# Sums of wi's rows by 64-row matmuls into two banks, with an ACT copy ahead of the DVE additions

**Profile.** The page is one execution under the profiler, slowest core; times in us unless marked ns, Lnnn a source line. Parts: engine busy times, 40 slices in busy tenths (PEclk is TensorE's granted clock), DMA queues, the critical chain, the costliest instruction groups (busy, mean ns, idle before and its releaser), DMA issues.

```text
span 106.8 us, 2457 instructions; the slowest of 8 cores (105.1 to 106.8 us)
## 1 busy us (share of the span) xinstructions
PE 98.4 (92%) x941; PEld 87.3 (82%) x941; DVE 67.3 (63%) x188; ACT 42.5 (40%) x79; POOL 38.6 (36%) x83
## 2 busy tenths in 40 slices
PE   4959999899697999899999999999999999999990
PEld 3639867565466999698799989997999999999990
DVE  4435699997889999934389269425467294227311
ACT  4100768478669137326433063273332203242200
POOL 6472609992009549999000500050001910000000
PEclk9999999999999999999999999999999999999999
DMA  1899999720000000000001100001001000001111
GB/s 22 219 253 361 279 244 293 244 72 3 6 0 3 0 3 6 0 0 0 6 0 49 49 0 0 6 0 55 0 0 52 0 6 0 0 0 61 37 52 52
DMA packets 3020, 6.50 MB, mean 61 GB/s; under 512 B 336, under 2 KB 1360, under 8 KB 2880
## 3 DMA queue, kind: packets, MB, share of 16 engines
q1 hardware_dynamic: 3008, 6.34, 20.1%
HBM read 5.29 MB, written 1.05 MB: 59 GB/s over the span
## 4 chain that ended last, share of the span: by engine, by line
PE 65%; DVE 17%; DMA 5%; POOL 5%; issue 4%; ACT 1%; SPq 0%; DVEq 0%; POOLq 0%
PE ps L837 8%; PE ps L839 7%; PE ps L838 7%; PE ps L813 6%; DMA kb_raw<-kbundle 5%; PE ps L815 5%; PE ps L814 5%; PE ps L720 4%; PE ps L730 3%; PE ps L822 3%; PE ps L756 3%; PE ps L644 3%; POOL wo L388 2%; DVE nm L1087 2%; PE ps L767 2%
## 5 line engine op out<-in xcount | busy, mean ns | idle before, releaser
L837 PE MATMUL ps<-wo,hh 128*128 128x256 f32 x64 | 19.0, 297 | 0.5 <-POOL wo L388 0.4
L813 PE MATMUL ps<-x1h,wi 128*128 128x256 f32 x64 | 18.7, 293 | 0.6 <-DVE x1l L1117 0.6
L839 PE MATMUL ps<-wo,hl 128*128 128x256 f32 x64 | 18.0, 281 | 0.0
L838 PE MATMUL ps<-wo,hh 128*128 128x256 f32 x64 | 18.0, 281 | 0.0
L815 PE MATMUL ps<-x1h,wi 128*128 128x256 f32 x64 | 17.9, 280 | 0.0
L814 PE MATMUL ps<-x1l,wi 128*128 128x256 f32 x64 | 17.9, 279 | 0.0
L1157 DVE SCALAR_TENSOR_TENSOR hl<-ps,hh 128x512 fp32r<-128x512 f32 x16 | 10.7, 687 | 9.6 <-ACT hh L549 9.6
L549 ACT ACTIVATE hh<-ps 128x512 fp32r<-128x512 f32 x16 | 9.4, 600 | 16.4 <-PE ps L822 16.3
L422 POOL TENSOR_TENSOR x<-x,ob_raw 128x256 f32<-128x256 f32 x8 | 6.8, 860 | 21.8 <-PE ps L644 20.5
L837 PEld LDWEIGHTS ps<-wo,hh 128*128 128x128 f32 x64 | 12.1, 188 | 1.7 <-POOL wo L388 0.9
L813 PEld LDWEIGHTS ps<-x1h,wi 128*128 128x128 f32 x64 | 12.0, 188 | 1.4 <-DVE x1l L1117 0.8
(11 more groups left out here) (138 smaller groups left out, 215.4 us busy)
## 6 DMA issues: line engine op xcount, KB each, us to landing
ob_raw<-obundle SPq DMA_DIRECT2D x1, 1152.0 KB, 15.3
xt<-x SPq DMA_DIRECT2D x4, 256.0 KB, 7.3
wi_raw<-wiT SPq DMA_DIRECT2D x2, 512.0 KB, 10.0
y<-x SPq DMA_DIRECT2D x8, 128.0 KB, 1.8
bt<-maskT SPq DMA_DIRECT2D x2, 256.0 KB, 9.7
lb_raw<-lowT SPq DMA_DIRECT2D x1, 448.0 KB, 15.9
kb_raw<-kbundle SPq DMA_DIRECT2D x1, 431.0 KB, 5.8
vb_raw<-vbundle SPq DMA_DIRECT2D x1, 320.0 KB, 6.6
```

Source lines behind the costliest of these rows:

```text
L813: pe.matmul(out, wi[:, 0, k, c], x1h[:, f % 2, k, :], start=k == 0 and i % 2 == 0, stop=False)
L837: pe.matmul(o, hh[:, i, c], wo[:, i, 0, :], start=i == 0, stop=False)
L838: pe.matmul(o, hh[:, i, c], wo[:, i, 1, :], start=False, stop=False)
L839: pe.matmul(o, hl[:, i, c], wo[:, i, 0, :], start=False, stop=i == FT - 1).then_inc(o_tile[t].sem, 1)
```

**Timings so far.**

| | before |
|---|---|
| median of 3 runs | 108.68 us (108.58 to 108.75) |
| profiled execution, own time | 108.53 us |
| its span | 106.8 us |
| PE busy | 98.4 us (92%) |
| DVE busy | 67.3 us (63%) |
| ACT busy | 42.5 us (40%) |
| POOL busy | 38.6 us (36%) |
| chain that ended last | PE 65%, DVE 17%, DMA 5%, POOL 5%, issue 4%, ACT 1% |

**Task.**

```
x = x + tanh(g_xattn) * attention(layernorm(x), ctx, mask, Wq, bq, Wk, bk, Wv, bv)     # 16 heads of 16
h = layernorm(x)
top1 = argmax(h @ gate_W.T + gate_b)                                                   # 8 experts
inter = relu(h @ wi_W.T + wi_b + (h @ lora_A[top1].T) @ lora_B[top1].T)                # rank 4, F = 1024
x = x + tanh(g_ffn) * (inter @ wo_W.T + wo_b)
```

**Change tried.** The sums are made in 64-row halves of the contraction: rows 0 to 63 into bank 0 of set 1, rows 64 to 127 into bank 1. ACT copies the second half's sums into a new tile wh, and DVE writes (-1 * first half) - wh into lb_raw. In ACT's order the copy stands behind the probabilities of unit 1 and ahead of the context copies of unit 0.

```diff
--- before.py
+++ after.py
@@ -112,6 +112,7 @@
         of_four, of_two = sb("of_four", [P, HT // 2]), sb("of_two", [P, 2])
         lows, masked = sb("lows", [P, 1]), sb("masked", [P, 1])
         gb_b = sb("gb_b", [P, GW])
+        wh = sb("wh", [P, T])
 
         xt, x1 = sb("xt", [P, U, NT, D]), sb("x1", [P, U, NT, D])
         xn, xf = sb("xn", [P, NT, D]), sb("xf", [P, PARTS, KT, T])
@@ -147,7 +148,7 @@
         tanh_done, bv_done, wob_done = (sem(n) for n in ("tanh_done", "bv_done", "wob_done"))
         g_full, gc_done, gA_hi, gA_done, gb_done = (sem(n) for n in ("g_full", "gc_done", "gA_hi", "gA_done", "gb_done"))
         wq_hi, wq_done, wi_hi, wi_done, wo_hi, wo_done = (sem(n) for n in ("wq_hi", "wq_done", "wi_hi", "wi_done", "wo_hi", "wo_done"))
-        w_full, w_row, lb_hi, lb_done = sem("w_full"), sem("w_row"), sem("lb_hi"), sem("lb_done")
+        w_full, wh_done, w_row, lb_hi, lb_done = (sem(n) for n in ("w_full", "wh_done", "w_row", "lb_hi", "lb_done"))
         k_full, kh_done, kl_done, km_done, kml_done, v_full, v_done = (
             sem(n) for n in ("k_full", "kh_done", "kl_done", "km_done", "kml_done", "v_full", "v_done"))
 
@@ -246,7 +247,7 @@
         k_ps = [banks[1][2][:, t * NB * SK:(t + 1) * NB * SK] for t in range(KT)]
         v_ps = banks[1][3][:, 0:D].rearrange("p (b v) -> p b v", b=NB)
         g_ps = banks[0][3][:, 0:GW]
-        w_ps = ucT_ps(0)
+        w_ps = [banks[1][r][:, 0:T] for r in range(2)]
 
         def by_batch(u):
             return u // PARTS
@@ -492,6 +493,10 @@
                 act.wait_ge(k_in, DMA)
                 act.activation(tg, tg, ACT.Tanh).then_inc(tanh_done, 1)
 
+            def half_sums():
+                act.wait_ge(w_full, 1)
+                act.activation(wh[:, :], w_ps[1], ACT.Copy).then_inc(wh_done, 1)
+
             def lowrank_weight():
                 act.wait_ge(w_row, PT)
                 act.activation(lbh[0:LK, :], lb_raw[0:LK, :], ACT.Copy).then_inc(lb_hi, 1)
@@ -567,6 +572,7 @@
             maxima_rows(1)
             probabilities(0, 1, 2, 3)
             probabilities(1, 0, 1, 2, 3)
+            half_sums()
             context_out(0, 0, 1)
             bias_high(1, later_cols)
             context_out(1, 0, 1)
@@ -636,7 +642,9 @@
                 for k in range(KT):
                     pe.wait_ge(wi_in[k], DMA)
                     for i in range(PT):
-                        last = pe.matmul(w_ps[i * PR:(i + 1) * PR, :], ones32[:, :], wi_raw[:, k, i * T:(i + 1) * T], start=k == 0, stop=k == KT - 1)
+                        for h in range(2):
+                            r = slice(h * SK, (h + 1) * SK)
+                            last = pe.matmul(w_ps[h][i * PR:(i + 1) * PR, :], ones32[r, :], wi_raw[r, k, i * T:(i + 1) * T], start=k == 0, stop=k == KT - 1)
                 last.then_inc(w_full, 1)
 
             def turn(dst, src, k):
@@ -1062,9 +1070,10 @@
 
             def weight_sums():
                 dve.wait_ge(lb_in, DMA)
-                dve.wait_ge(w_full, 1)
+                dve.wait_ge(wh_done, 1)
                 for i in range(PT):
-                    dve.tensor_scalar(lb_raw[R_W:R_B, i * T:(i + 1) * T], w_ps[i * PR:i * PR + TERMS, :], -1.0, None, ALU.mult).then_inc(w_row, 1)
+                    dve.scalar_tensor_tensor(lb_raw[R_W:R_B, i * T:(i + 1) * T], w_ps[0][i * PR:i * PR + TERMS, :], -1.0,
+                                             wh[i * PR:i * PR + TERMS, :], ALU.mult, ALU.subtract).then_inc(w_row, 1)
 
             def split_x(n):
                 xh_done.wait(dve, n)
```

**Effect.** The edit hardly moved the run time (+0.48%).

| | before | after |
|---|---|---|
| median | 108.66 us (20 runs) | 109.05 us (20 runs) |
| ratio of the times | | 1.0048, 95% interval 1.0026 to 1.0070 |
| span of the profiled execution | 106.8 us | 107.4 us |
| PE busy | 98.4 us | 98.5 us |
| DVE busy | 67.3 us | 68.1 us |

The account below looks back on a forecast made before the run. Around 26 us a relay between engines, from wi's row sums through DVE's lb_raw writes to the reciprocal, was taken to bound the kernel. The sum was 108.68 + 0.4 = 109.1 us; predicted 109.05 us, between 108.7 and 109.4.

Parts of the forecast that it names:

- A delay here passes one for one to the end: Behind the reciprocal at 28.87 us, residual, x1, its split and first hidden matmuls follow one for one, unless later waits have slack.
- An added link of about 0.4 us: Between wi's row sums and DVE's writes, ACT's 128x256 copy takes 0.39 us; with hand-over DVE starts about 0.42 us later.
- The two-input writes cost no more than the one-input ones: DVE's four lb_raw writes took 1.78 us; the two-input form also costs 0.44 us each, so they end near 29.25 us.
- TensorE gains nothing: At wi's row sums, 32 records of 64x32 replace 16 of 128x32; that shape took 1.09 us against 1.10 us.
- Two delays meet: Before the reciprocal, context copies slip 0.8 us, turns end near 29.25 us as DVE frees: one delay of about 0.4 us.
- The way to no loss: Values through sums: one tile shape closes a 0.18 us gap, later waits swallow the rest; 108.6 us. Within 0.2%: chance 0.3.

**Why the prediction was right, and where a term was off.**

**Main cause.** The change puts one more link into a relay that bounds the kernel near 26 us: TensorE's sums of wi's rows, then ACT's copy of the second half, then DVE's writes of lb_raw, then DVE's reciprocal and residual of unit 0, from which x1 is turned and split for the first hidden matmuls of the feed-forward part. The time from the first sum matmul to the reciprocal was 3.01 us and became 3.50 to 3.71 us, by core. Putting ACT's copy alone into the kernel before gave 3.42 to 3.44 us; making the sums in 64-row halves alone, without the copy, gave 3.08 to 3.28 us. So the copy and its hand-over are 0.42 us and the matmuls 0.07 to 0.27 us; together 0.49 to 0.69 us, against 0.49 to 0.70 us measured. The measured time rose by 0.48% (0.26 to 0.70), 0.52 us.

**A delay here passes one for one to the end: right.** The prediction took this from the chain of waits. From the first hidden matmul to the end of the span every core took 73.8 to 74.0 us, before, after, and in every variant, even with the relay 1.45 us longer by four added DVE copies, where the time rose by 1.49% (0.74 to 2.24). Between the reciprocal and the first hidden matmul lie 4.06 us, before and after, on every core. The whole times follow as far as their spread lets them be read. Among the runs in which every core stayed under 107.5 us (a bound that was chosen afterwards) the mean was 108.50 us for the kernel before, 108.56 with the sums in halves and no copy, 108.74 with a copy that DVE doesn't wait for, 108.89 with a copy on DVE, and 108.90, of two runs only, with ACT's copy alone: 0.07, 0.25, 0.39 and 0.40 us more. The stretch was longer by 0.07 to 0.27, 0.23, 0.46 and 0.42 us.

**An added link of about 0.4 us: right.** It was priced by another ACT copy of the same shape at 0.39 us. The trace after has 0.39 us and 0.02 us to start it. An equally long DVE copy in ACT's stead, with ACT untouched, made the stretch 3.46 us: that the relay is longer matters, not which engine makes it so.

**The two-input writes cost no more than the one-input ones: right.** Four took 1.78 us in both forms.

**TensorE gains nothing: right in direction, mis-sized.** This is the term that was off. It took the sixteen matmuls of 64x32 to cost what the value matmuls of that shape do, 1.09 us, and so nothing over the eight of 128x32, 1.10 us. They took 1.17, 1.29 or 1.38 us by core. A part of this was a reading of unlike figures: 1.09 us is a length in the timeline, to the modelled end of the last matmul, and 1.10 us a piece of the chain of waits, to the hand-over. By the timeline the eight of 128x32 took 1.07 us, the value matmuls 1.09, and the sixteen of 64x32 1.10 or 1.15 on four cores, 1.28 on three and 1.36 on one. To the hand-over the eight took 1.10 us and the sixteen 1.17 us or more. For the value matmuls the kernel before has a figure of that kind too: ACT, which waits for those of unit 1, began 1.18 us behind the first of them on every core, and 1.16 us are left without the 0.02 us that ACT takes to start. So some 0.06 us of the term could be read from the profile of before, and on four cores that is nearly all of it. The rest, 0.12 or 0.21 us on the other four, goes with one late matmul: the last of the 32 records starts 0.19 or 0.22 us behind the one before it there, and 0.01 or 0.06 us elsewhere. Moving both waits for wi's loads ahead of all the matmuls left the same spread, so those waits aren't the reason; what is stays open.

**Two delays meet: right that they don't add, but only one shows.** The copy does push ACT's context copies back, from 0.74 to 1.47 us behind the first sum matmul on the slowest core. The turns of the context then end at 29.25 us. The forecast had the same 29.25 us, but that is chance, as the sums began 0.12 us later in the execution that was profiled afterwards: behind the first sum matmul it is 3.27 us, where 3.39 were forecast. DVE isn't free until 29.45 us, 3.47 us behind it, so the relay alone sets the start. With a copy of the same size in ACT's order, DVE not waiting for it, the late turns held the reciprocal up by 0.23 us. So mending the relay alone would leave that much, and mending the place in ACT's order alone would gain nothing: with the copy on DVE and ACT untouched the stretch was still 3.46 or 3.47 us.

**The way to no loss: it didn't come.** It wanted the 0.18 us between the value matmuls and the sums to close once both have one tile shape. The gap was 0.18 to 0.20 us before, by core, and 0.18 or 0.19 us afterwards. It is no matter of shape but a wait for ACT, whose probabilities of unit 1 the sums are made to wait for (`pT_done.wait(pe, 1, 1)`, ahead of them in both kernels). In the kernel before, slowest core, this is ACT's second instruction of them in the timeline, and the wait of TensorE's queue ahead of the sums (durations in ns, start in us):

```profile
25.16 0.59 ACT L529 ACTIVATE pT<-ps 128x512 f32<-128x512 f32 x1
L637 PEldq EVENT_SEMAPHORE  x1: 955/955/955, 24.8 to 24.8; - x1
```

One instruction of the queue carries two waits, for those probabilities and for the first load of wi; the load had long landed, since ACT read it from 17.57 us on. On every core, before and after, ACT's instruction ends 0.10 us ahead of the first sum matmul and the wait 0.06 us ahead. The Trainium skill says in TensorEngine Tiling (Array Packing), Key Properties, that changing the tiling mode drains TensorE. No run here can show such a drain, as the wait for ACT is over later than the value matmuls.

**The number.** Forecast 109.05 us within 108.7 to 109.4; measured 109.05 us. That it came out to the hundredth is luck: the twenty runs lie between 108.58 and 110.34 us, and the sum held 0.4 us of change where 0.52 was measured, with an interval of 0.28 to 0.76. The times can't tell 0.4 from 0.52; it is the trace that shows the 0.07 to 0.27 us of the matmul term, which the sum had at nothing.

**What to carry to other kernels.**

Follow a small result to the engine that must use it before another form of the matmul is chosen: a form that needs a second bank also needs the halves brought together, and if that takes a copy, a whole instruction enters the relay, here 0.42 us for 128x256 on ACT with its hand-over, and 0.46 us on DVE itself. No run tried DVE reading both banks without a copy. A price for a term has to be read in the view of the figure that it is set against: a length in the timeline isn't a piece of the chain of waits. Before putting an instruction into an in-order engine ahead of other work, look for what that work releases; a delay that hides behind a longer one comes out once the longer one is mended. And where everything behind a point takes the same time in every run, a stretch of the trace in front of it measures a change better than a handful of whole times.

**What the runs showed of the hardware.**

- By the timeline, sixteen f32 matmuls of 64x32, 256 columns each, in two accumulating rounds into two banks, took 1.10 or 1.15 us on four cores, 1.28 on three and 1.36 on one. The same number in the same shape without accumulation took 1.09 us on every core, and eight of 128x32 in two accumulating rounds 1.07 us.
- A 1.91 us idle stretch of TensorE, made by four added DVE copies, was followed by a fall of the granted clock to 0.50 for some 3 us on two of eight cores and by none on the other six. It cost those two 1.0 and 1.1 us more. The Trainium skill has in TensorE: Matmul & The Clock Gate, HAM oscillation, that waits between bursts of matmuls bring the clock down to half and that the next burst starts slow; the granted clock of 0.50 on two cores agrees, and the six others show that a wait as long as this one need not do it. A wait in front of TensorE can thus cost more than its length, on some cores.
- Four DVE copies of 128x256 out of one bank took 1.42 us in the chain, where one took 0.42 us: behind one another, about 0.33 us each, (1.42 - 0.42) / 3.
- In a part of the runs, of the kernel before too, one core's span is 108 us or more. In the run with four DVE copies, two such cores started the sums at 27.11 us where the others started between 24.05 and 25.36 us, and were no slower behind them. So that spread lies in the first 27 us. The chain of waits of these two begins with the load of kb_raw, which took 5.9 and 6.2 us from issue to landing, against 3.7 to 5.6 us on the other six; it was not followed further.
